# Second attention of a two-layer model: the low parts of queries and keys made by Pool from a copy in SBUF, values in three units instead of four

### What does this kernel compute?

```python
def _L1_attn_ref(hidden_states, Wq, Wkv, Wo, bo):
    scale = DIM_HEAD ** (-0.5)
    q = hidden_states @ Wq
    kv = hidden_states @ Wkv
    k, v = jnp.split(kv, 2, axis=-1)
    ...  # heads to batch
    scores = jnp.einsum('bid,bjd->bij', q, k) * scale
    probs = jax.nn.softmax(scores, axis=2)
    out = jnp.einsum('bij,bjd->bid', probs, v)
    ...  # batch to heads
    return out @ Wo + bo

x = L0_attn_x                       # (2, 1024, 128)
x = x + _L0_attn_ref(_layernorm(x), ...)
x = x + _L0_ffn_ref(_layernorm(x), ...)
x = x + _L1_attn_ref(_layernorm(x), ...)
x = x + _L1_ffn_ref(_layernorm(x), ...)
```

### Which lines change?

ScalarE, behind the two high halves of a query or key piece, makes a third pass over the PSUM bank into a new SBUF tile `copy`, for which it first waits until Pool is done with the copy before. Pool makes the low part from `copy` and the high part, two instructions of 64 x 512, at the unit behind the one of the piece; VectorE makes none. TensorE's wait for the side bank is now for ScalarE's copy. The semaphore `qk_taken` becomes `k_taken` and `q_taken`. The eight parts of a block's values go 3, 3, 2 into three units (before 2, 2, 2, 2 and 2, 2, 1, 3 into four), and the last value piece moves from unit 14 to unit 15.

```diff
@@ -678,9 +678,9 @@
     BLOCKS = UNITS // PER_BLOCK
     END = UNITS + 2 * PER_BLOCK
     SLOTS, PROBS, TURNED, RING = 3, 2, 2, 3
-    PIECES, QK = 6, 4
-    PIECE_AT = [2, 4, 6, 11, 9, 14]
-    VALUES_AT = [[], [], [], [], [0, 1], [2, 3], [4, 5], [6, 7], [], [], [], [], [0, 1], [2, 3], [4], [5, 6, 7]]
+    PIECES, QK, KEYS = 6, 4, 2
+    PIECE_AT = [2, 4, 6, 11, 9, 15]
+    VALUES_AT = [[], [], [], [], [0, 1, 2], [3, 4, 5], [6, 7], [], [], [], [], [], [0, 1, 2], [3, 4, 5], [6, 7], []]
     LOAD_AT, SPLIT_AT = 7, 8
 
     def unit(self, u):
@@ -722,6 +722,20 @@
         if u % self.PER_STEP == 13 and n - 1 < self.BLOCKS or n == self.BLOCKS and i == 5:
             return n - 1
         return None
+
+    def low_on_pool(self, n):
+
+        return n < self.QK
+
+    def copies(self, s, n):
+
+        on_pool = [i for i in range(self.QK) if self.low_on_pool(i)]
+        return len(on_pool) * s + on_pool.index(n) + 1
+
+    def copied_before(self, s, n):
+
+        on_pool = [i for i in range(self.QK) if self.low_on_pool(i)]
+        return (s, n - 1) if n > on_pool[0] else (s - 1, on_pool[-1])
 
     def weights_at(self, u, place):
 
@@ -753,10 +767,12 @@
         neg_max, sums = sb("neg_max", [P, plan.PER_STEP]), sb("sums", [P, 2, plan.PER_BLOCK])
         inv, inv_wide = sb("inv", [P, plan.PER_BLOCK]), sb("inv_wide", [P, TPB, L1_PER, L1_HD])
         inv_sb, attnT = sb("inv_sb", [P, HALF]), sb("attnT", [P, HALF])
+        copy = sb("copy", [P, HALF])
 
         w_in = [T["l1_w_ready"], sem("w_in")]
         w_hi_ready, w_lo_ready = sem("w_hi_ready"), sem("w_lo_ready")
-        qk_products, qk_hi, qk_taken = sem("qk_products"), sem("qk_hi"), sem("qk_taken")
+        qk_products, qk_hi, copied = sem("qk_products"), sem("qk_hi"), sem("copied")
+        k_taken, q_taken = sem("k_taken"), sem("q_taken")
         v_products, v_taken, keys_in = sem("v_products"), sem("v_taken"), sem("keys_in")
         scores_ready, max_ready, probs_ready = sem("scores_ready"), sem("max_ready"), sem("probs_ready")
         turned_ready, quad_in = sem("turned_ready"), [sem(f"quad_in{i}") for i in range(plan.RING)]
@@ -777,6 +793,10 @@
         def in_place(m, a, c):
             return probsT[BANDS[c], m % plan.RING, a].rearrange("p k i -> p (k i)")
 
+        def taken(s, n):
+
+            return (k_taken, plan.KEYS * s + n + 1) if n < plan.KEYS else (q_taken, QB * s + n - plan.KEYS + 1)
+
         def by_tile(tokens):
 
             return tokens.rearrange("p (a t i) -> p t a i", a=4, t=TPB)
@@ -794,7 +814,7 @@
 
             def copy_keys(s, half):
                 columns = slice(half * HALF, (half + 1) * HALF)
-                sp.wait_ge(qk_taken, plan.QK * s + half + 1)
+                sp.wait_ge(k_taken, plan.KEYS * s + half + 1)
                 for h, rows in enumerate(HALVES):
                     for part in (k_hi, k_lo):
                         sp.dma_start(part[HALVES[1 - h], s % BATCH, h, columns].bitcast(F32),
@@ -845,10 +865,10 @@
             def score(u):
                 s, qb, h, t = plan.unit(u)
                 if u % plan.PER_STEP == 0:
-                    pe.wait_ge(qk_taken, plan.QK * s + 3)
+                    pe.wait_ge(q_taken, QB * s + 1)
                     pe.wait_ge(keys_in, COPIES * (s + 1))
                 if u % plan.PER_STEP == plan.PER_BLOCK:
-                    pe.wait_ge(qk_taken, plan.QK * (s + 1))
+                    pe.wait_ge(q_taken, QB * (s + 1))
                 wait(pe, probs_ready, u - plan.SLOTS + 1)
                 rows = q[:, s % BATCH, h, (qb * TPB + t) * P:(qb * TPB + t + 1) * P]
                 for c in range(0, SEQ, HALF):
@@ -871,7 +891,7 @@
                 if k == KT - 1:
                     last.then_inc(values_done, 1)
 
-            side_reader = [qk_taken, 0]
+            side_reader = [q_taken, 0]
 
             def side_free(reader, count):
                 wait(pe, *side_reader)
@@ -895,7 +915,8 @@
 
             for n in range(plan.PIECES):
                 project(0, n, first_bank(n))
-            pe.wait_ge(qk_taken, plan.QK)
+            pe.wait_ge(k_taken, plan.KEYS)
+            pe.wait_ge(q_taken, QB)
             pe.wait_ge(v_taken, plan.PIECES - plan.QK)
             pe.wait_ge(*T["consts_loaded"])
             score(0)
@@ -912,8 +933,10 @@
                     mix(n)
                 if u < U and (made := plan.piece_at(u)) is not None:
                     s, p = made
-                    if p < plan.QK:
-                        side_free(qk_taken, plan.QK * s + p + 1)
+                    if plan.low_on_pool(p):
+                        side_free(copied, plan.copies(s, p))
+                    elif p < plan.QK:
+                        side_free(*taken(s, p))
                     else:
                         side_free(v_taken, (plan.PIECES - plan.QK) * s + p - plan.QK + 1)
                     project(s, p, side[:])
@@ -948,7 +971,7 @@
                     else:
                         last = nc.vector.scalar_tensor_tensor(q[HALVES[1 - h], b, h, columns], bank[rows, :], L1_SCALE,
                                                               q[rows, b, h, columns].bitcast(F32), ALU.mult, ALU.subtract)
-                last.then_inc(qk_taken, 1)
+                last.then_inc(k_taken if is_key else q_taken, 1)
 
             def invert(n):
                 dve.wait_ge(probs_ready, plan.PER_BLOCK * (n + 1))
@@ -971,7 +994,8 @@
                                         ALU.add).then_inc(mix_added, 1)
 
             for n in range(plan.QK):
-                low(0, n, first_bank(n))
+                if not plan.low_on_pool(n):
+                    low(0, n, first_bank(n))
             maximum(0)
             for u in range(plan.END):
                 n, i = divmod(u, plan.PER_BLOCK)
@@ -985,7 +1009,8 @@
                     divide(n)
                 if (n := plan.add_at(u)) is not None:
                     add_mix(n)
-                if 0 < u <= U and (made := plan.piece_at(u - 1)) is not None and made[1] < plan.QK:
+                if 0 < u <= U and (made := plan.piece_at(u - 1)) is not None and made[1] < plan.QK and (
+                        not plan.low_on_pool(made[1])):
                     low(*made, side[:])
 
         @block.scalar
@@ -1004,6 +1029,10 @@
                 for h, rows in enumerate(HALVES):
                     nc.scalar.activation((k_hi if is_key else q)[rows, s % BATCH, h, columns], bank[rows, :], ACT.Copy,
                                          scale=1.0 if is_key else L1_SCALE).then_inc(qk_hi, 1)
+                if plan.low_on_pool(n):
+                    if plan.copies(s, n) > 1:
+                        act.wait_ge(*taken(*plan.copied_before(s, n)))
+                    nc.scalar.activation(copy[:], bank, ACT.Copy, scale=1.0 if is_key else L1_SCALE).then_inc(copied, 1)
 
             def take_values(s, n, bank):
                 i = n - plan.QK
@@ -1054,6 +1083,7 @@
                 pool.wait_ge(w_hi_ready, g + 1)
                 nc.gpsimd.tensor_tensor(w_lo[:, g % 2], w[g % 2][:], w_hi[:, g % 2].bitcast(F32), ALU.subtract).then_inc(
                     w_lo_ready, 1)
+                pool.wait_ge(w_lo_ready, g + 1)
 
             def place_part_of_quad(m):
                 pool.wait_ge(turned_ready, QUAD * (m + 1))
@@ -1063,13 +1093,29 @@
                     for c in range(4):
                         nc.gpsimd.dma_start(in_place(m, a, c), as_turned(m, a, c)).then_inc(quad_in_pool[m % plan.RING], 16)
 
+            def low(s, n):
+                columns, is_key = piece(n)
+                b = s % BATCH
+                pool.wait_ge(copied, plan.copies(s, n))
+                for h, rows in enumerate(HALVES):
+                    high, out = (k_hi, k_lo[rows, b, h, columns]) if is_key else (q, q[HALVES[1 - h], b, h, columns])
+                    last = nc.gpsimd.tensor_tensor(out, copy[rows, :], high[rows, b, h, columns].bitcast(F32), ALU.subtract)
+                last.then_inc(k_taken if is_key else q_taken, 1)
+                pool.wait_ge(*taken(s, n))
+
             split(0)
+            for n in range(plan.QK):
+                if plan.low_on_pool(n):
+                    low(0, n)
             pool.wait_ge(*T["consts_loaded"])
             nc.gpsimd.tensor_tensor(T["x"][:], T["x"][:], bias_row.unsqueeze(1).broadcast_to([P, TILES, P]),
                                     ALU.add).then_inc(x_biased, 1)
+            pool.wait_ge(x_biased, 1)
             for u in range(U):
                 if (g := plan.weights_at(u, plan.SPLIT_AT)) is not None:
                     split(g)
+                if u > 0 and (made := plan.piece_at(u - 1)) is not None and plan.low_on_pool(made[1]):
+                    low(*made)
                 if u % QUAD == QUAD - 1:
                     place_part_of_quad(u // QUAD)
```

### What does the profiler show before the change?

The page is one execution under the profiler, slowest core; times in us unless marked ns, Lnnn a source line. Parts: engine busy times, 40 slices in busy tenths (PEclk is TensorE's granted clock), DMA queues, the critical chain, the costliest instruction groups (busy, mean ns, idle before and its releaser), DMA issues. The chain is left out here.

```text
span 1510.6 us, 20195 instructions
## 1 busy us (share of the span) xinstructions
PE 1309.5 (87%) x6408; PEld 781.0 (52%) x6408; DVE 1290.3 (85%) x2123; ACT 802.9 (53%) x1324; POOL 391.1 (26%) x669
## 2 busy tenths in 40 slices
PE   6999999995688888988898888988888569999998
PEld 3444444444454444444454444544443248888886
DVE  6878788816689989998999999999997369999998
ACT  2256666652555555555555555555554136666665
POOL 4322122211233333332333333333333001111110
PEclk9999999976789999999999999999999679999999
DMA  6601000000378876887778777887777228766762
GB/s 190 230 30 30 30 30 30 2 1 1 74 195 210 201 195 170 199 213 187 202 187 214 202 196 187 198 219 198 198 185 184 55 65 186 162 151 148 161 149 72
DMA packets 82089, 216.53 MB, mean 143 GB/s; under 512 B 22080, under 2 KB 31936, under 8 KB 77824
## 3 DMA queue, kind: packets, MB, share of 16 engines
q1 hardware_dynamic: 57264, 148.04, 38.5%
q0 software_dynamic: 24576, 67.14, 18.3%
q10 hardware_dynamic: 144, 0.07, 0.0%
HBM read 54.07 MB, written 9.96 MB: 42 GB/s over the span
## 5 line engine op out<-in xcount | busy, mean ns | idle before, releaser
L1020 ACT ACTIVATE a_probs<-a_scores,a_neg_max 128x1024 f32<-128x1024 f32 x256 | 285.3, 1114 | 261.4 <-DVE a_neg_max L927 259.3
L1064 POOL DMA_DIRECT2D a_probsT<-a_turned x512 | 247.7, 492 | 524.7 <-PE a_out_ps L869 277.1
L869 PE MATMUL a_out_ps<-a_probsT,a_v 128*64 128x512 f32 x1024 | 273.0, 658 | 67.8 <-DMA a_probsT<-a_turned 62.9
L927 DVE TENSOR_REDUCE a_neg_max<-a_scores 128x1 f32<-128x1024 f32 x256 | 307.9, 1203 | 18.9 <-PE a_scores L857 17.0
L937 DVE STREAM_TRANSPOSE a_turned<-a_probs 128x1024 f32<-128x1024 f32 x256 | 315.3, 1232 | 6.7 <-ACT a_probs L1020 4.1
L856 PE MATMUL a_scores<-a_k_hi,a_q 128*128 128x512 f32 x512 | 222.6, 435 | 18.5 <-ACT a_probs L1020 15.6
L579 ACT ACTIVATE a_probsT<-a_slots 128x1024 f32<-128x1024 f32 (+1 forms) x192 | 153.3, 810 | 111.5 <-PE a_slots L401 110.1
L857 PE MATMUL a_scores<-a_k_lo,a_q 128*128 128x512 f32 x512 | 205.8, 402 | 0.0
L869 PEld LDWEIGHTS a_out_ps<-a_probsT,a_v 128*64 128x64 f32 x1024 | 69.9, 146 | 198.0 <-issue 198.0
L856 PEld LDWEIGHTS a_scores<-a_k_hi,a_q 128*128 128x128 f32 x512 | 99.4, 194 | 96.9 <-ACT a_probs L1020 52.5
L1322 ACT ACTIVATE silu<-gate 128x512 f32<-128x512 f32 x132 | 79.1, 600 | 98.0 <-PE gate L1278 97.7
(11 more groups left out here) (192 smaller groups left out, 2152.7 us busy)
## 6 DMA issues: line engine op xcount, KB each, us to landing
a_probsT<-a_turned POOLq DMA_DIRECT2D x512, 128.0 KB, 4.5
a_probsT<-a_turned SPq DMA_DIRECT2D x512, 128.0 KB, 4.6
moe_comb<-comb_dram SPq DMA_DIRECT2D x64, 512.0 KB, 6.5
a_k_hi<-a_k_hi SPq DMA_DIRECT2D x64, 128.0 KB, 2.7
a_k_lo<-a_k_lo SPq DMA_DIRECT2D x64, 128.0 KB, 2.7
moe_w<-moe_w_dram SPq DMA_DIRECT2D x33, 192.0 KB, 4.9
a_q<-stacks_dram SPq DMA_DIRECT2D x32, 128.0 KB, 2.7
a_k<-stacks_dram SPq DMA_DIRECT2D x8, 512.0 KB, 4.1
```

The lines of the kernel that those rows point to most:

```text
L869: last = nc.tensor.matmul(out_ps[rows, :], v[:, s % BATCH, k, rows], probsT[:, (L1_PER * n + h) % plan.RING, :, k, :], start=k == 0, stop= ...
L927: nc.vector.tensor_reduce(neg_max[:, i:i + 1], scores[:, u % plan.SLOTS, :], axis=AX.X, op=ALU.max, negate=True).then_inc(max_ready, 1)
L1020: nc.scalar.activation(probs[:, u % plan.PROBS, :], scores[:, u % plan.SLOTS, :], ACT.Exp, bias=neg_max[:, j:j + 1], accum_out=sums[:, n % ...
L1064: nc.gpsimd.dma_start(in_place(m, a, c), as_turned(m, a, c)).then_inc(quad_in_pool[m % plan.RING], 16)
```

### How fast was the old version?

| what | before |
|---|---|
| time, median of 3 runs | 1505.99 us (1499.41 to 1509.47) |
| time of the profiled execution | 1512.38 us |
| its span | 1510.6 us |
| PE busy | 1309.5 us (87%) |
| DVE (VectorE) busy | 1290.3 us (85%) |
| ACT (ScalarE) busy | 802.9 us (53%) |
| POOL busy | 391.1 us (26%) |

### What happened to the run time?

New time over old: 1.0267, so slower.

The changed kernel takes 1544.33 us (median of 4 runs, 1535.11 to 1554.26) against 1504.14 us for the kernel before on the same chip: ratio 1.0267, 95% interval 1.0194 to 1.0341. It is slower, by 1.9 to 3.4%, where 46 us of gain were forecast. The profiled execution has a span of 1541.1 us.

What follows compares the result with a forecast made beforehand. VectorE was taken to bound the second attention. Freed 7.9 us less 5.0 us of charges left 2.9 us a step, 46 us in all, so 1460 us, between 1430 and 1495 us 8 times in 10.

Steps and rivals of the forecast that it cites:

- what would leave it: VectorE, second attention: low parts and their waits, 7.9 us of a step of about 48.9 us, all leave VectorE.
- Pool's subtraction: Pool's low part of a query or key piece, estimated at 2 x 1.4 us.
- off the path: Pool's low parts cost no time as long as ScalarE's next copy doesn't wait for them.
- ScalarE's third pass: ScalarE's added copy delays an exponential and Pool may hold it up; charged 1 us a step.
- the quads among themselves: SyncE's eight placing DMAs, 7.57 us to issue: earlier values relieve them, quicker pace tightens them; charged 1 us a step.
- the other side: Pool, busy issuing DMAs, delays ScalarE's next copy and exponentials, 3 us for each of two pieces a step; slower: 0.05.
- the other limits: Charges against the gain, 5.0 us a step: TensorE's value bursts 3, placing 1, ScalarE's pass with Pool 1.
- three parts of the values in a unit: TensorE's bursts: three such units in a row outrun the lead of two scores; charged 3 us a step.

### Why was the prediction wrong?

**The main cause.** The second attention runs in steps of 16 units; every four units make a quad of transposed probabilities, which SyncE and Pool put in place by DMAs, so that its buffer is free for VectorE to write again. Pool's low part of the keys comes late, and it is a link in front of just this: SyncE copies each low key part to other partitions, and in its program those copies stand ahead of the DMAs of the step's first quad. SyncE waits for the keys, the placing waits behind it, and VectorE waits for the placing. With the copies moved behind the placing DMAs in that queue, and Pool still making all low parts, the kernel took 1511.34 us (ratio to before 1.001) instead of 1544.33 us (1.027); with only the keys' low parts back on VectorE, and no copy of theirs, it took 1505.01 us (1.0004). The new order alone, in the kernel before, gave nothing (1.0031).

How much later, in one step of each kernel: before, ScalarE's high part of the first key piece began at 696.12 us and SyncE issued the copy at 699.18 us, 3.06 us later. After the change this took 4.54 us, as the timeline shows:

```profile
664.04 1.20 ACT L1030 ACTIVATE a_k_hi<-a_side 64x512 fp32r<-64x512 f32 x2
...
665.26 0.60 ACT L1035 ACTIVATE a_copy<-a_side 128x512 f32<-128x512 f32 x1
...
665.94 2.61 POOL L1102 TENSOR_TENSOR a_k_lo<-a_copy,a_k_hi 64x512 fp32r<-64x512 f32 x2 [6.73 <-ACT a_copy L1035]
...
668.58 0.50 SPq L820 DMA_DIRECT2D a_k_hi<-a_k_hi  x1
```

VectorE now reaches the second half of a step 2.6 us sooner (22.5 instead of 25.1 us after the step's first maximum, mean of 14 steps), while the quad that it needs there is issued 1.7 us later (27.0 instead of 25.3 us). It waits 37.9 us for quads in 720 us, where it waited 0.7 us before. Of the 2.6 us only the smaller part is VectorE's freed time: in the kernel before with nothing changed but the values in three units, it reached the second half at 23.3 us and the quad was issued at 24.9 us, and that kernel lost nothing. What the late keys add is the quad's side: 27.0 us instead of 24.9.

**What held.** VectorE was the busiest engine of the second attention before the change, 667.8 of 720 us, and the size of what would leave it was right: 7.9 us a step were forecast, and (40.7 + 38.0 + 8.4 + 24.1) us in 14.9 steps, 7.5 us, are gone. Pool's subtraction was sized right too: 2 x 1.4 us estimated, 2 x 1.27 us measured, against 2 x 0.68 us on VectorE, 1.9 times as long. By the Trainium skill, page "GPSIMD Engine Reference", section 3.1, an fp32 elementwise operation of two inputs takes 1.96 times as long on GpSimd as on VectorE; the 1.9 of this trace, at 512 elements a partition, nearly agrees.

**The step that failed: whom Pool's low part holds up.** The prediction put it off the path as long as ScalarE's next copy needn't wait for it, and charged 1 us a step for that and ScalarE's third pass together. In the steps ScalarE waited for Pool once in 720 us, 1.4 us; only ahead of the first step did it wait much, three times 1.7 us, about the 5.2 us lost there. The reader that mattered was SyncE, which waited 100.2 us in 720 us for Pool's low keys, 7.2 us a step, and whose first quad of a step went out 1.7 us later than before; the prediction looked at SyncE's queue only for the quads among themselves ("I charge 1 us"). The time it gave for the other side, about 1530 us, came near by luck, by the wrong route: in the steps ScalarE was not the one that stood behind Pool.

**The mis-sized term: the other limits.** 5.0 us a step were charged for everything that would take back the gain. VectorE's idle time before maxima and transposes rose from 16.8 us in 14.9 steps to 146.4 us in 14.4 steps, from 1.1 to 10.2 us a step, thus by 9.0 us, and 7.5 - 9.0 = -1.5 us a step is the loss inside the steps. Of the 10.2 us scores are 5.9 us (before 0.7), quads 2.6 us (before 0.05), exponentials 1.4 us (before 0.2). The 3 us charged to three parts of the values in a unit did not show as a cost of theirs: with the values back in four units the changed kernel took 1548.09 us (1.029) and still waited 93.6 us for scores in 720 us, and with three units and nothing else the kernel before took 1507.99 us (1.0024), its step 48.6 us instead of 48.4.

**Why there is no gain even without the late keys.** In the two kernels that cure the loss, VectorE's work fell and the time stayed at that of before. Its wait for scores took the place of the work: with the key copies moved behind the placing DMAs 95.0 us in 720 us, 6.4 us a step; with the keys on VectorE and the queries on Pool 65.1 us, as its groups over 420 to 1140 us show:

```profile
L960 DVE STREAM_TRANSPOSE a_turned<-a_probs 128x1024 f32<-128x1024 f32 x238 | 293.2, 1232 | 24.6 <-ACT a_probs L1049 12.2 <-DMA a_probsT<-a_turned 11.6
L950 DVE TENSOR_REDUCE a_neg_max<-a_scores 128x1 f32<-128x1024 f32 x238 | 287.0, 1206 | 66.1 <-PE a_scores L877 65.1
```

This points to a second loop, of TensorE's work in program order and the placing that its values wait for, already about as long as VectorE's before the change; no run shows it alone. TensorE's share of that loop and SyncE's were not parted: in the changed kernel TensorE is busy 85% of the span, and SyncE's issues cover 41.7 us of a 50.0 us step. Nor was the mended order tried with the values in four units. Both stay open. The 5 us ahead of the first step stay lost with the order mended, since ScalarE waits for Pool there as before (1.70, 1.67 and 1.66 us).

### To carry to other kernels

Before work moves to a slower engine, list every reader of its result, DMA queues too, and for each what stands behind it in its program: a queue that waits for a late tile delays all transfers behind the wait, whether they need the tile or not. An engine that is busy nearly all of a stage (VectorE 240.4 of 260 us here) needn't be the only limit there; if another is nearly as long, the relief of one turns into waits for the other, as 95.0 us of waiting for scores did here. And when a stage is freed, ask which buffers and transfers it will now ask for sooner.

### What did the runs show of the hardware?

TensorE's work right after a wait can cost nearly twice, and often doesn't. The twelve matmuls of three value parts took 2.80 us where TensorE had been busy and 5.39 us at 693.63 us, after a wait of 3.25 us. That was the worst of the 16 such groups that the timeline of the changed kernel shows behind a wait for a quad: two more took 4.10 and 4.49 us, and thirteen, one of them behind a wait of 3.10 us, took 2.79 or 2.80 us. Busy time in three stretches of the changed kernel; the columns are the stretch, its length, PE, PEld, DVE, ACT, POOL, the granted clock, DMA share and GB/s:

```profile
671.00:680.00 9.00, 8.74 (x39) 4.14 (x35) 5.77 (x5) 5.43 (x9) 5.02 (x7) 1.00 0.98 242
680.00:694.00 14.00, 8.06 (x41) 5.81 (x43) 10.87 (x12) 9.21 (x18) 8.74 (x17) 0.95 0.94 229
694.00:706.00 12.00, 12.00 (x44) 4.28 (x40) 6.70 (x7) 2.95 (x6) 3.41 (x4) 0.77 0.58 140
```

After a stretch in which TensorE was busy 8.06 of 14 us the granted clock of the next 12 us was 0.77 of full speed, a mix of its two levels of 1.2 and 2.4 GHz. The Trainium skill, page "TensorE: Matmul & The Clock Gate", part 1, says that the array's clock is halved when the engine has been idle; the near doubling from 2.80 to 5.39 us agrees. The DMA wait of 3.25 us thus cost TensorE 3.25 + 2.59 us, nearly 6 us, here, and VectorE then waited 3.43 us for the scores behind it.

SyncE's issue of a placing DMA isn't of fixed length: eight took 4.99 us in the kernel with the key copies moved behind the placing DMAs and 8.42 us in the changed one, where 24 in a row took 30.34 us, 1.26 us each.
